# The dispatch division moved to the evacuation of gate and up, and two gathers as products of rounded halves

**Profiler page.** The page is one execution under the profiler, slowest core; times in us unless marked ns, Lnnn a source line. Parts: engine busy times, 40 slices in busy tenths (PEclk is TensorE's granted clock), DMA queues, the critical chain, the costliest instruction groups (busy, mean ns, idle before and its releaser), DMA issues.

```text
span 198.1 us, 3851 instructions
## 1 busy us (share of the span) xinstructions
PE 190.1 (96%) x1220; PEld 142.3 (72%) x1220; DVE 126.9 (64%) x269; ACT 103.2 (52%) x210; POOL 82.3 (42%) x61
## 2 busy tenths in 40 slices
PE   7997999999999999999999988999999999999994
PEld 5975999999999999999999965764444543344352
DVE  2557987797777878779777669754665432452331
ACT  1586876777777677677774330437258321122110
POOL 2269998778877678876884040100000000000000
PEclk9999999999999999999999999999999999999999
DMA  5999958856885865973790799999999999552200
GB/s 150 268 369 339 326 159 261 272 183 212 234 270 158 274 230 131 345 239 106 197 233 21 273 370 376 357 382 369 370 379 319 296 351 242 139 131 75 61 0 28
DMA packets 24907, 47.01 MB, mean 237 GB/s; under 512 B 1600, under 2 KB 11968, under 8 KB 24896
## 3 DMA queue, kind: packets, MB, share of 16 engines
q1 hardware_dynamic: 23664, 43.52, 68.2%
q10 hardware_dynamic: 1232, 3.35, 6.9%
HBM read 46.73 MB, written 0.13 MB: 237 GB/s over the span
## 4 chain that ended last, share of the span: by engine, by line
PE 81%; DMA 7%; issue 5%; DVE 3%; SPq 1%; POOL 1%; ACT 0%; POOLq 0%; DVEq 0%
PE bank L623 15%; PE bank L397 10%; PE bank L637 7%; PE bank L438 6%; PE bank L442 6%; PE bank L440 6%; PE bank L414 5%; PE bank L410 5%; DMA raw<-in_ctx_dram 5%; PE bank L412 5%; PE bank L423 5%; PE bank L647 2%; PE bank L654 2%; PE bank L541 2%; PE bank L592 2%
## 5 line engine op out<-in xcount | busy, mean ns | idle before, releaser
L890 POOL TENSOR_TENSOR c_lo<-raw,c_hi 128x1024 fp32r<-128x1024 f32 (+1 forms) x25 | 53.9, 2156 | 21.5 <-ACT c_hi L738 21.1
L973 DVE TENSOR_TENSOR cT_lo<-bank,cT_hi 128x512 fp32r<-128x512 f32 (+1 forms) x50 | 31.7, 675 | 10.1 <-ACT cT_hi L730 8.8
L730 ACT ACTIVATE cT_hi<-bank 128x512 fp32r<-128x512 f32 (+1 forms) x48 | 25.6, 586 | 9.2 <-PE bank L397 9.2
L438 PE MATMUL bank<-c_hi,pT_hi 128*128 128x258 f32 x98 | 29.9, 305 | 0.0
L442 PE MATMUL bank<-c_hi,pT_lo 128*128 128x258 f32 x98 | 27.6, 282 | 0.0
L440 PE MATMUL bank<-c_lo,pT_hi 128*128 128x256 f32 x98 | 27.5, 281 | 0.0
L397 PE MATMUL bank<-tab,raw 128*128 128x128 f32 x196 | 25.6, 273 | 1.1 <-DMA raw<-in_ctx_dram 1.1
L885 POOL TENSOR_TENSOR c_hi<-raw,zero 128x512 fp32r<-128x512 f32 (+1 forms) x25 | 25.6, 1026 | 1.9 <-DMA raw<-in_ctx_dram 1.9
L397 PEld LDWEIGHTS bank<-tab,raw 128*128 128x128 f32 x196 | 22.1, 141 | 1.5 <-DMA raw<-in_ctx_dram 1.5
L745 ACT ACTIVATE pT_hi<-bank 128x512 fp32r<-128x512 f32 (+1 forms) x25 | 14.8, 590 | 15.1 <-PE bank L423 14.9
L410 PE MATMUL bank<-cT_hi,q_hi 128*128 128x512 f32 (+1 forms) x50 | 21.4, 428 | 0.3 <-DVE q_lo L1022 0.3
(11 more groups left out here) (152 smaller groups left out, 288.8 us busy)
## 6 DMA issues: line engine op xcount, KB each, us to landing
raw<-in_ctx_dram SPq DMA_DIRECT2D x24, 512.0 KB, 4.0
bias<-biases_dram ACTq DMA_DIRECT2D x10, 320.0 KB, 5.0
late_gu<-in_L_ffn_Wg_dram SPq DMA_DIRECT2D x3, 1024.0 KB, 10.1
late_gu<-in_L_ffn_Wu_dram SPq DMA_DIRECT2D x3, 1024.0 KB, 12.1
late_d<-in_L_ffn_Wd_dram SPq DMA_DIRECT2D x3, 1024.0 KB, 13.5
early_gu<-in_L_ffn_Wg_dram SPq DMA_DIRECT2D x4, 512.0 KB, 4.8
early_gu<-in_L_ffn_Wu_dram SPq DMA_DIRECT2D x4, 512.0 KB, 5.2
early_d<-in_L_ffn_Wd_dram SPq DMA_DIRECT2D x4, 512.0 KB, 4.9
```

The lines of the kernel that those rows point to most:

```text
L438: nc.tensor.matmul(bank[6 + r][:, 0:D + 2], ph, c_hi[:, slot, t, :], start=(t == 0), stop=False)
L730: nc.scalar.activation(cT_hi[:, g % 2, h, 0:n], bank[h][:, 0:n], ACT.Copy).then_inc(cThi_rdy, 1)
L890: nc.gpsimd.tensor_tensor(c_lo[:, slot, 0:nt, :], raw[:, slot, 0:nt, :], c_hi[:, slot, 0:nt, 0:D].bitcast(fp32), ALU.subtract).then_inc(cl ...
L973: nc.vector.tensor_tensor(cT_lo[:, g % 2, h, 0:n], bank[h][:, 0:n], cT_hi[:, g % 2, h, 0:n].bitcast(fp32), ALU.subtract).then_inc(cTlo_rdy, 1)
```

**Timings so far.**

| what | value |
|---|---|
| time, median of 3 runs | 200.11 us (199.77 to 200.24) |
| the profiled execution | 200.13 us, span 198.1 us |
| TensorE busy | 190.1 us, 96% of the span |
| VectorE busy | 126.9 us, 64% |
| ScalarE busy | 103.2 us, 52% |
| granted TensorE clock | 1.00 |
| chain that ended last | TensorE 81%, DMA 7%, issue 5%, VectorE 3% |

**Computes.**

```python
x = layernorm(x); se = layernorm(slot_embeds) * scale
logits   = einsum('bnd,esd->bnes', x, se)
dispatch = softmax(logits, axis=1)                 # over the tokens
combine  = softmax(logits.reshape(b, n, -1), -1)   # over all slots
slots = einsum('bnd,bnes->besd', x, dispatch)
gate  = gelu(einsum('besd,edf->besf', slots, Wg) + bg)
up    = einsum('besd,edf->besf', slots, Wu) + bu
eout  = einsum('besf,efo->beso', gate * up, Wd) + bd
return einsum('bns,bso->bno', combine, eout)
```

**Modification.** The dispatch exponentials of all pieces are left undivided. The reciprocals of the sums, one for each slot and so one for each partition of gate and up, are multiplied in where gate and up are read from PSUM and get their bias. The sums of piece 0 come from a product with one column of ones, issued behind its gather. The slots of piece 0 are copied by VectorE and ScalarE, half each. The logits of piece 0, which the combine softmax needs, are no longer computed a second time: the transposed logits are copied to SBUF by ScalarE and transposed back. The gathers of pieces 1 and 2 are each three products per chunk (hi by hi, hi by lo, lo by hi) of operands split into a rounded half (a copy by ScalarE) and a rest (a subtraction by VectorE). The copies of the transposed dispatch to SBUF and its division go.

```diff
@@ tensor
             def dispatch_sums():
-                pe.wait_ge(disp_rdy, 1)
-                nc.tensor.matmul(bank[2][:, 0:P], ones_sq[:, :], disp[:, 0:P], start=True, stop=True
+                nc.tensor.matmul(bank[2][:, 0:1], disp[:, 0:P], ones_sq[:, 0:1], start=True, stop=True
                                  ).then_inc(dsum_ps, 1)
+            def first_logits_back():
+                pe.wait_ge(LT_rdy, 1)
+                nc.tensor.transpose(bank[L_BANK[0]][:, 0:P], dT[:, 0, :], ident).then_inc(L_ps, 1)
             def transpose_dispatch(n):
-                pe.wait_ge(dT_rdy, n)
+                pe.wait_ge(dexp_rdy, n)
             def gather(n):
-                    nc.tensor.matmul(bank[b][:, at:at + (hi - lo) * P], xn[:, k * P:(k + 1) * P],
-                                     disp[:, lo * P:hi * P], start=True, stop=True).then_inc(slots_ps, 1)
+                    to, chunk, w = bank[b][:, at:at + (hi - lo) * P], slice(k * P, (k + 1) * P), (hi - lo) * P
+                    if n == 0:
+                        last = nc.tensor.matmul(to, xn[:, chunk], disp[:, 0:P], start=True, stop=True)
+                    else:
+                        pe.wait_ge(xnlo_rdy, 1)
+                        nc.tensor.matmul(to, xn_hi[:, chunk], disp_hi[:, 0:w], start=True, stop=False)
+                        nc.tensor.matmul(to, xn_hi[:, chunk], disp_lo[:, 0:w], start=False, stop=False)
+                        last = nc.tensor.matmul(to, xn_lo[:, chunk], disp_hi[:, 0:w], start=False, stop=True)
+                    last.then_inc(slots_ps, 1)
             logits(1, (1,))
+            gather(0)
             dispatch_sums()
-            gather(0)
             transpose_logits(1)
...
-                        pe.wait_ge(slots_rdy, {0: 1, 1: 3, 3: 5}[p])
+                        pe.wait_ge(slots_rdy, {0: 2, 1: 4, 3: 6}[p])
...
                 if p == 0:
                     logits(2)
-                    logits(0)
+                    first_logits_back()
                     transpose_dispatch(1)
@@ scalar
+            act.wait_ge(xn_rdy, 1)
+            nc.scalar.activation(xn_hi[:, :], xn[:, :], ACT.Copy).then_inc(xnhi_rdy, 1)
+            def dispatch_hi(n):
+                lo, hi = PIECES[n]
+                act.wait_ge(disp_ps, n)
+                nc.scalar.activation(disp_hi[:, 0:(hi - lo) * P], bank[DISP_BANK[n]][:, 0:(hi - lo) * P], ACT.Copy
+                                     ).then_inc(disphi_rdy, 1)
...
+            act.wait_ge(diag_rdy, 1)
+            nc.scalar.activation(dT[:, 0, :], bank[LT_BANK[0]][:, 0:P], ACT.Copy).then_inc(LT_rdy, 1)
             act.wait_ge(shift_ps, 1)
             nc.scalar.activation(disp[:, 0:P], bank[3][:, 0:P], ACT.Exp).then_inc(disp_rdy, 1)
             copy_logits(0, 1)
+            copy_slots(0)
             exp_dispatch(1)
...
                 if p == 0:
                     copy_logits(1, 2)
+                    dispatch_hi(1)
                     copy_logits(2, 0)
                     copy_slots(1)
...
                 if p == 2:
+                    dispatch_hi(2)
                     combine_copy(0)
                     copy_slots(2)
                     combine_copy(1)
@@ vector
-            def dispatch_norm(n):
+            def inverse_sums(n):
                 lo, hi = PIECES[n]
                 dve.wait_ge(dexp_rdy, n)
                 link(nc.vector.reciprocal(cinv[:, lo:hi], csum[:, lo:hi]))
-                nc.vector.tensor_tensor(dT[:, lo:hi, :], dT[:, lo:hi, :],
-                                        cinv[:, lo:hi].unsqueeze(2).broadcast_to([P, hi - lo, P]), ALU.mult
-                                        ).then_inc(dT_rdy, 1)
-            def dispatch_copy(n):
+            def dispatch_lo(n):
...
-                dve.wait_ge(disp_ps, n)
-                nc.vector.tensor_copy(disp[:, lo * P:hi * P], bank[DISP_BANK[n]][:, 0:(hi - lo) * P]
-                                      ).then_inc(disp_rdy, 1)
+                dve.wait_ge(disphi_rdy, n)
+                nc.vector.tensor_tensor(disp_lo[:, 0:w], bank[DISP_BANK[n]][:, 0:w],
+                                        disp_hi[:, 0:w].bitcast(fp32), ALU.subtract).then_inc(disp_rdy, 1)
-            def first_slots():
-                dve.wait_ge(dsum_ps, 1)
-                link(nc.vector.reciprocal(dinv[:, :], bank[2][:, 0:P]))
-                dve.wait_ge(slots_ps, 2)
-                nc.vector.tensor_tensor(slotsT[:, :, 0:P], bank[1][:, 0:DK * P].rearrange("p (k s) -> p k s", k=DK),
-                                        dinv[:, :].unsqueeze(1).broadcast_to([P, DK, P]), ALU.mult
-                                        ).then_inc(slots_rdy, 1)
...
-            first_slots()
+            copy_slots(0)
+            dve.wait_ge(dsum_ps, 1)
+            link(nc.vector.reciprocal(cinv[:, 0:1], bank[2][:, 0:1]))
             dispatch_max(1).then_inc(cmax_rdy, 1)
-            dispatch_norm(1)
+            dve.wait_ge(xnhi_rdy, 1)
+            nc.vector.tensor_tensor(xn_lo[:, :], xn[:, :], xn_hi[:, :].bitcast(fp32), ALU.subtract
+                                    ).then_inc(xnlo_rdy, 1)
...
-                if p == 2:
-                    dispatch_norm(2)
...
-                    nc.vector.tensor_tensor(gate[:, p % 2, :], bank[(6, 7)[p % 2]][:, :],
-                                            bias[:, p % BSLOTS, 0:F], ALU.add
-                                            ).then_inc(gate_rdy, 1)
+                    if p in (1, 4):
+                        inverse_sums({1: 1, 4: 2}[p])
+                    nc.vector.scalar_tensor_tensor(out=gate[:, p % 2, :], in0=bank[(6, 7)[p % 2]][:, :],
+                                                   scalar=cinv[:, p:p + 1], in1=bias[:, p % BSLOTS, 0:F],
+                                                   op0=ALU.mult, op1=ALU.add).then_inc(gate_rdy, 1)
                     if p == 0:
-                        dispatch_copy(1)
+                        dispatch_lo(1)
...
                     if p == 2:
-                        dispatch_copy(2)
+                        dispatch_lo(2)
```

More of the change, by code:

```diff
@@ L81, in perceiver_kernel @@
         s0 = sb("s0", [P, 1])
-        lsum = sb("lsum", [P, 1])
         linv = sb("linv", [P, 1])
@@ L136, in perceiver_kernel @@
         combT = dT
-        disp = sb("disp", [P, SLOTS], fp32, ffn)
+        disp = sb("disp", [P, P], fp32, ffn)
+        disp_hi = sb("disp_hi", [P, 4 * P], fp32r, ffn)
+        disp_lo = sb("disp_lo", [P, 4 * P], fp32r, ffn)
+        xn_hi = sb("xn_hi", [P, D], fp32r, ffn)
+        xn_lo = sb("xn_lo", [P, D], fp32r, ffn)
         comb = sb("comb", [P, SLOTS], fp32, ffn)
@@ L145, in perceiver_kernel @@
         diag = sb("diag", [P, P], fp32, ffn)
-        dinv = sb("dinv", [P, P], fp32, ffn)
         conv = ExitStack()
@@ L192, in perceiver_kernel @@
         z_rdy, zT_ps, xn_rdy, xnT_rdy = sem("z_rdy"), sem("zT_ps"), sem("xn_rdy"), sem("xnT_rdy")
-        L_ps, L_rdy, LT_ps = sem("L_ps"), sem("L_rdy"), sem("LT_ps")
-        cmax_rdy, dexp_rdy, dT_rdy = sem("cmax_rdy"), sem("dexp_rdy"), sem("dT_rdy")
-        disp_ps, disp_rdy = sem("disp_ps"), sem("disp_rdy")
+        L_ps, L_rdy, LT_ps, LT_rdy = sem("L_ps"), sem("L_rdy"), sem("LT_ps"), sem("LT_rdy")
+        cmax_rdy, dexp_rdy = sem("cmax_rdy"), sem("dexp_rdy")
+        disp_ps, disp_rdy, disphi_rdy = sem("disp_ps"), sem("disp_rdy"), sem("disphi_rdy")
+        xnhi_rdy, xnlo_rdy = sem("xnhi_rdy"), sem("xnlo_rdy")
         sq_set, diag_rdy, shift_ps, dsum_ps = sem("sq_set"), sem("diag_rdy"), sem("shift_ps"), sem("dsum_ps")
@@ L345, in perceiver_kernel @@
         DISP_BANK = (None, 3, 0)
-        SLOTS_AT = (((1, 0), (1, P)), ((4, 0), (5, 0)), ((7, 0), (0, 0)))
+        SLOTS_AT = (((1, 0), (5, 0)), ((4, 0), (5, 0)), ((7, 0), (0, 0)))
         UP_BANK = (2, 0)
@@ L1110, in dispatch_norm @@
                 link(nc.vector.reciprocal(cinv[:, lo:hi], csum[:, lo:hi]))
-                nc.vector.tensor_tensor(dT[:, lo:hi, :], dT[:, lo:hi, :],
-                                        cinv[:, lo:hi].unsqueeze(2).broadcast_to([P, hi - lo, P]), ALU.mult
-                                        ).then_inc(dT_rdy, 1)
-            def dispatch_copy(n):
+            def dispatch_lo(n):
                 lo, hi = PIECES[n]
-                dve.wait_ge(disp_ps, n)
-                nc.vector.tensor_copy(disp[:, lo * P:hi * P], bank[DISP_BANK[n]][:, 0:(hi - lo) * P]
-                                      ).then_inc(disp_rdy, 1)
+                w = (hi - lo) * P
+                dve.wait_ge(disphi_rdy, n)
+                nc.vector.tensor_tensor(disp_lo[:, 0:w], bank[DISP_BANK[n]][:, 0:w],
+                                        disp_hi[:, 0:w].bitcast(fp32), ALU.subtract).then_inc(disp_rdy, 1)
             def copy_slots(n):
@@ L1163, in _ @@
                         dve.wait_ge(hid_rdy, p)
-                    nc.vector.tensor_tensor(up[:, :], bank[UP_BANK[p % 2]][:, :],
-                                            bias[:, p % BSLOTS, F:2 * F], ALU.add
```

(6 more changed lines are left out.)

**Forecast.** TensorE was taken to bound the kernel where the change acts. Four savings summing to 1.8 us, less 0.1 to 0.2 coming back, gave 200.1 - 1.65 = 198.45 us, between 197.9 and 199.3.

**After the run.** Faster: a run takes 0.58% less time than it did.

The changed kernel takes 198.78 us (median of 5 runs, 198.28 to 198.97) against 200.02 us of the kernel before on the same chip (199.77 to 200.24). The ratio is 0.9942, with a 95% interval from 0.9925 to 0.9959, which is 0.8 to 1.5 us less. The profiled execution took 198.42 us, its span is 196.4 us, and the granted clock is 1.00 as before.

What follows compares the result with a forecast made beforehand.

Steps and rivals of the forecast that it cites:

- whatever leaves TensorE's queue leaves the time: From 134.18 us on, the chain of waits is nearly all TensorE; work removed there shortens the time if other engines' copies keep up.
- The opening, forecast at 0.7: Start of the expert loop: gate product no longer waits for the first slots' division, starting near 133.45 instead of 134.18 us.
- The logits, forecast at 0.35: Piece at 136.11, 2.36 us: one transpose at 0.12 replaces the small products at 0.47, saving 0.35 us.
- The two gathers, forecast at 0.35 and 0.4: Gathers of 1.49 and 1.91 us become six rounded products each, at 1.05 and 1.4 plus 0.1 each for format change.
- What comes back, forecast at 0.1 to 0.2: Behind the shorter first gather, VectorE's up, hidden product and slot copy end after TensorE is ready, costing 0.1 to 0.2 us.
- The strongest way to the other side: Rounding behind ScalarE's GELU table load delays both late gathers over a microsecond each, ending about 200.8 us; chance of slower 0.04.
- half a microsecond had been forecast: Rounding on ScalarE, then the rest on VectorE, fit under the up product with about half a microsecond to spare.
- No wait for weights grew: Weights were already loaded ahead before the change, so there is no wait for them to grow.

**Why the prediction was right, and which term was mis-sized.**

**The main cause.** The kernel became 1.24 us faster by its medians and 1.42 us by the traces, because TensorE, which is busy 96% of the span and carries the chain of waits through the expert stage, lost one wait and does three pieces of its own work in less time. The measure in the traces is the stretch from the start of the first logits product to the start of the last VectorE operation, 65.67 us before and 64.25 after. With the parts undone one at a time in the changed kernel, the old opening (sums ahead of the gather, long reciprocal, division of the first slots) costs 0.60 us, the plain gathers cost 0.41, and the logits computed a second time instead of transposed back cost 0.32. Moving the division for the later pieces, which gives the change its name, is worth nothing alone: with only that done to the kernel before, the stretch stayed at 65.67 us. The same move for the first piece is what lets the division go from the opening.

**That whatever leaves TensorE's queue leaves the time: right.** With the plain gathers or with the logits computed again, where only TensorE's path was altered, the stretch changed by what the pieces of the chain add to, within 0.02 us. The 1.25 us of multiplications that left VectorE (0.56 and 0.69) had been off the path and gave nothing.

**The opening, forecast at 0.7: the size right, the path to it wrong.** The opening is what stands ahead of the first gate product. That product started 4.41 us behind the first logits product and then 3.74 in the timeline (134.18 - 129.77 and 133.21 - 129.47), 0.67 less; with the old opening put back into the changed kernel it was 4.40. But the forecast had the new product wait for ScalarE, for its copy of 384 columns of logits and then its half of the slots. These terms, 132.48 + 0.49 + 0.35, give 133.32, and the forecast set 133.45 without naming the 0.13 between; on the same clock the product came at 129.77 + 3.74 = 133.51. ScalarE's half took 0.28 us, ended at 132.91, and the product started only 0.30 later. What precedes the product is the transposing of the logits by TensorE, 132.73 to 133.28 on the chain, which the forecast left out. In all eight traces these transposes start 0.05 us behind the end of ScalarE's copy of the logits and 3.25 to 3.26 us behind the first logits product, so the copy seems to set them, and neither the new order of gather and sums nor the sums in one column moved them. That the two paths end near each other was luck. One copy of both halves by VectorE, in place of the two shared ones, left the stretch at 64.24 us against 64.25: the half copies were not on the path.

What TensorE had waited for is the reciprocal of 128x128, 0.97 us, and the division behind it. The reciprocal is a good half of the 0.67: added alone to the changed kernel, such a reciprocal brought 0.35 us back. The rest is the division of both halves, 0.43 to 0.44 us, against a copy that adds 0.15 to the chain. The reciprocal's own length was not the gain, since TensorE's transposes of logits lay beneath it.

The reciprocal of 128 columns takes 0.96 us and that of one column 0.17, about 6 ns a column; a copy of 384 columns takes 0.55 and one of 128 columns 0.29, about 1 ns a column. The Trainium skill's page "VectorE: DVE Perf Modes", in "First, the fixed hardware budget", says that the reciprocal is an iterative divide with a repeat count of 8. The traces fit that in kind, with a column at about six times that of a copy; the repeat count itself no run here shows.

**The logits, forecast at 0.35: right.** The logits of the third piece and those of the first piece, computed a second time, took 2.36 us on the chain. With those of the first piece transposed back instead it is 1.91 + 0.11, and with them computed again in the changed kernel the stretch grew by 0.32.

**The two gathers, forecast at 0.35 and 0.4: the term that was mis-sized.** They gave 0.25 and 0.30, together 0.2 us less than forecast. The price of the rounded gathers was right: from the start of each to the start of what follows it they take 1.15 us (139.29 to 140.44) and 1.53 (153.91 to 155.44), and the forecast had 1.15 and 1.5. The price of the plain ones was too high. It was 1.49 and 1.91, their lengths on the chain, where the first product also carries about 0.09 us of overlap with the piece ahead. From start to start they take 1.39 (140.60 to 141.99) and 1.82 (155.34 to 157.16). The forecast set a length that includes the overlap against a sum of distances that does not. On the chain the first rounded product has it too, 0.37 and 0.43 us, 0.19 and 0.20 more than its neighbours.

The rest of that excess, 0.11 us, stands in the timeline from start to start. The changed kernel's second late gather:

```profile
153.91 0.50 PE L605 MATMUL bank<-disp_hi,xn_hi 128*128 128x512 f32 x1
154.25 0.40 PE L606 MATMUL bank<-disp_lo,xn_hi 128*128 128x512 f32 x1
154.50 0.40 PE L607 MATMUL bank<-disp_hi,xn_lo 128*128 128x512 f32 x1
...
155.44 0.60 PE L616 MATMUL bank<-tab,comb 128*128 128x128 f32 x4
```

The same gather in plain fp32, in the kernel before (two records a product; the last line is what follows):

```profile
155.34 0.70 PE L592 MATMUL bank<-disp,xn 128*128 128x512 f32 x1
155.87 0.59 PE L592 MATMUL bank<-disp,xn 128*128 128x512 f32 x1
156.30 0.59 PE L592 MATMUL bank<-disp,xn 128*128 128x512 f32 x1
...
157.16 0.60 PE L601 MATMUL bank<-tab,comb 128*128 128x128 f32 x4
```

The first rounded product stands 0.34 us ahead of the second, the others 0.23 to 0.25 apart. The first plain record stands 0.53 ahead of the second, the others 0.43 apart. So the first product pays about 0.1 in either format, and this is no price of the rounding that the gain would lose. In both kernels the piece ahead works on tiles of 128x64 (128*64 in the record) and the gather on 128x128. In the attention stage, where plain transposes of 128x128 tiles are followed by rounded products of the same tile shape, the first of them stands 0.31 ahead as well, the next 0.23:

```profile
79.88 0.48 PE L410 MATMUL bank<-cT_hi,q_hi 128*128 128x512 f32 x1
80.19 0.40 PE L412 MATMUL bank<-cT_lo,q_hi 128*128 128x512 f32 x1
80.42 0.39 PE L414 MATMUL bank<-cT_hi,q_lo 128*128 128x512 f32 x1
```

So a change of tile shape goes with 0.1 us without a change of format, and a change of format with 0.08 without a change of shape; where both change at once it was 0.11 and not their sum. The Trainium skill's page "FP8 and Floating Point Precision", in "TensorE Precision Notes", says that true fp32 takes four passes through the array. The trace comes near it: a plain product of 512 columns is two records of 0.43, 0.86 us, and a rounded one 0.235, so 3.7 times. Two plain products are then 1.72 us and the six rounded ones that replace them 1.41, which is the gain of about 0.3.

**What comes back, forecast at 0.1 to 0.2: right.** With the gather shorter, TensorE arrives at the transposes of the hidden tile before VectorE has made it; they take 0.56 us on the chain instead of 0.44, and with plain gathers 0.44 again. VectorE's three steps:

```profile
139.41 0.75 DVE L1188 SCALAR_TENSOR_TENSOR up<-bank,cinv,bias 128x512 f32<-128x512 f32 x1 [0.74 <-PE bank L638]
140.20 0.69 DVE L1197 TENSOR_TENSOR hid<-gate,up 128x512 f32<-128x512 f32 x1
140.81 0.55 DVE L1155 COPY slots_or_se<-bank 128x384 f32<-128x384 f32 x1
```

The hidden product ends at 140.89, and the transposes start at 140.94. Half of these 0.12 us is the price of the new evacuation, which the forecast did not name: with the plain addition for the first pair (0.69 us instead of 0.75), in the kernel with the old opening put back, the transposes take 0.50.

**The strongest way to the other side, rounding behind the table load: did not happen.** The rest of the second piece was written by 138.67 (138.11 + 0.56) and its gather began at 139.29, 0.6 us to spare; that of the third by 153.58 (152.89 + 0.69), before 153.91, 0.3 us to spare where half a microsecond had been forecast. **No wait for weights grew: right.** The trace of the changed kernel has none in the expert stage.

**The sum.** Forecast: 0.7 + 0.35 + 0.35 + 0.4 - 0.15 = 1.65. Measured piece by piece: 0.67 + 0.34 + 0.25 + 0.30 - 0.12 = 1.44, against the 1.42 of the stretch. The time of 198.78 us lies within the range given, 0.33 above the likeliest value. The gain by the medians, 1.24, is 0.41 below the forecast: 0.2 of it is the gathers, and 0.18 the distance between the medians and the stretch, which is within the spread of single executions. The kernel before came out 0.08 below the 200.1 that the forecast started from.

**What to carry to other kernels.**

On the engine that bounds, take the price of a replacement and of what it replaces in the same measure, both from start to start or both from the chain; the overlap of pipelined matmuls is about 0.1 us per group here, a third of what a gather of six products gained. A long operation that one engine waits for is worth the wait and not its length: see what the waiting engine has to do beneath it, since that is what it will be busy with when the wait is gone. Where effects are smaller than the spread of executions, a fixed stretch within the trace tells more than medians: with one reciprocal added to the changed kernel the stretch grew by 0.35 us, and the median of ten runs lay 0.06 above that of the changed kernel.

**What the runs showed of the hardware that was not expected.**

- The first matmul of 128x128 tiles behind matmuls of 128x64 tiles starts its successor about 0.1 us late, whatever the format and width: rounded 0.34 us for 512 columns and 0.28 for 384 (139.29 to 139.57), against 0.23 to 0.25 and 0.17 to 0.18 for the following ones; plain fp32, 512 columns, 0.53 against 0.43.
- The multiply and add with a scalar from each partition takes 0.75 us for 128x512 from PSUM, the plain addition of a bias 0.69. Fourteen of the sixteen evacuations took this 0.06 longer in the kernel with only the division moved, with no effect on the stretch. In the changed kernel one of the sixteen is waited for, and costs its 0.06.
- Operations of VectorE in a row can overlap: a copy of 128 columns lasts 0.29 us by itself and adds 0.15 to the chain behind a reciprocal of 128 columns.
